# Recommender tower on one core: the top layers once for two blocks, new orders, ten gathers earlier

## The chip, the core and the metric

One core of a Trainium2 chip runs the whole kernel. The metric is the device time of one execution in microseconds (us). Three runs of the kernel before gave 2480.16, 2481.14 and 2483.42 us; the median is 2481.14 us. A difference of about 0.2% (5.0 us) is what a measurement of this kernel can tell from no change.

## The reference

2048 samples have 39 fields each. A field's id picks a row of 16 numbers from its own table, so a sample becomes x0 with 39 rows and 16 columns. Three layers follow, cut here to their core:

```python
e = stack([tbl_f[ids[:, f]] for f in range(39)], axis=1)         # 2048 x 39 x 16
for idx, (W, b) in enumerate([(w0, b0), (w1, b1), (w2, b2)]):    # 128 outputs each
    z = relu(einsum('bhd,bkd,hks->bsd', x0, xk, W) + b)
    # layers 0 and 1: the first 64 outputs are the next xk, the last 64 go to "direct"; layer 2: all go
logit = sum(concatenate(direct, axis=1), axis=-1)                # over the 16 columns: 256 per sample
h = relu(concatenate([logit, dense_ctx], axis=1) @ W_top1 + b_top1)   # 272 -> 512
h = relu(h @ W_top2 + b_top2)                                         # 512 -> 256
y = h @ W_top3                                                        # 256 -> 1
```

Everything is in 32-bit floats.

## The kernel before

**Blocks and steps.** The 2048 samples are 16 blocks of 128. A block is worked in 4 steps (k = 0 to 3) of 4 of the 16 columns, so that a tile has 128 samples x 4 columns = 512 elements on its free axis. Each layer multiplies x0 rows with xk rows elementwise, in pairs of tiles (1024 elements), and TensorE (PE) multiplies these products with the weights and sums them in one PSUM bank per layer.

**Three kinds of product.** VectorE (DVE) makes every product (`multiply`, L726). A pair of kind F stays in plain 32-bit floats and needs 4 matmul records of double length. Pairs of kind P and D are split into a high part (ScalarE, ACT, L583 and L588) and a remainder, "low": for P the remainder is made by GpSimd (POOL, L475), for D by DVE itself (L754). Such a pair needs 4 matmuls with the high part and 2 with the low part. The strings in `VECTOR` (L35) are DVE's order: F, D and P are products, `l` is a D remainder. Per step these are 24 products and 7 D remainders on DVE, 9 P remainders on POOL.

**Orders written out by hand.** `TENSOR` (L44) is PE's order in a step: `Hh3` is segment H (first part of layer 2), high part, pair 3; `1l6` is segment 1 (layer 1), low part, pair 6; T is the last part of layer 2. The segments 0 and 1 that run in a step belong to the next step, since layers 0 and 1 are one step ahead of layer 2. The words without such a code are tasks that happen only in some steps: `dense` and `half0`, `half1` at k = 2 (a transpose of the dense inputs and of the next block's gathered rows), `top1` at k = 1, `top2` and `top3` at k = 3. `SCALAR_AT` and `POOL_AT` (L51, L64) say after how many high parts or remainders of a segment ACT and POOL do their tasks, for example `finish2` and `add01`, the sums over the columns. `SLOTS` (L79) says how many gathers POOL issues after each of the 36 remainders of a block: 9, 12, 8 and 10 in the four steps.

**Gathers.** One gather is one indirect DMA issued by POOL for one field of 128 samples (L465), 39 a block. The last 16 in a block already belong to the block after the next (`EARLY`, from slot 22 on). The prologue gathers all of block 0. In body 0 POOL issues all 39 fields of block 1 and 16 of block 2; the 39 are spread over the slots before slot 19 and the early ones follow from slot 22. Before the first of them POOL waits for the ids of block 1 (`load_ids(1)`, L405 in SyncE's, SP's, program).

**Top layers.** For each block but the last, `top1` (L858) makes 4 output tiles, each from two matmuls with 128 rows of `W_top1` and one with the 16 dense rows (L867, L868); ACT applies relu (L655); `top2` (L871) is 8 matmuls, `top3` (L879) two. All are 128 columns wide, 32-bit, and each matmul is two records in the trace. They, the transposes and the warm-up share one PSUM bank, `misc`. Block b's top layers run inside block b+1. Those of the last block are split: `last_top1` (L885) does what it can before `Th0` of the last step; the rest (L932 to L944) is the end of the kernel.

**Loop.** `run` (L318) writes out block 0, loops over blocks 1 to 14 with `engine.Fori`, and writes out block 15. Each engine has its own loop and its own copy of the code.

**Buffers between the engines.** Two F products, three P products, three P high parts and two P remainders, one D product in PSUM. POOL can therefore be at most two remainders ahead of PE.

Of the kernel before, what the change touches and what calls it, by code (L numbers as in the profile page):

```python
# [11 lines left out]
P = 128  # L12
# [25 lines left out]
    "H": "DPlDPlDFFl",  # L38
    "1": "PDPFlFDPlDPFl",
# [12 lines left out]
    "top2": ("H", 3),  # L52
    "top3": ("1", 4),
    "embD": ("1", 0),
    "top1": ("1", 5),
    "maps2": ("H", 2),
    "maps0": ("H", 5),
    "maps1": ("0", 1),
    "rep": ("T", 0),
    "half0": ("1", 2),  # L60
    "half1": ("1", 7),
    "dense": ("H", 2),
}
POOL_AT = {  # L64
    "finish2": ("H", 1),
    "add01": ("H", 0),
    "add2": ("H", 1),
# [3 lines left out]
EARLY_FIELDS = 32  # L71
WARM = 10
# [35 lines left out]
def build(nc, ins, y_out):  # L108
# [3 lines left out]
    with ExitStack() as ctx:  # L112
# [35 lines left out]
        denseT_y = sb("denseT_y", [HALF + 1, P])  # L148
# [6 lines left out]
        zsum = sb("zsum", [P, 2, P])  # L155
# [3 lines left out]
        h1 = sb("h1", [P, 4, P])  # L159
        h2 = sb("h2", [P, 2, P])  # L160
# [27 lines left out]
        s_tr = sem("s_transposed")  # L188
        s_trout = sem("s_transposes_read")
# [26 lines left out]
        s_top = sem("s_top_psum")  # L216
        s_topr = sem("s_top_read")
# [119 lines left out]
        def _(sp):  # L337
# [54 lines left out]
            sp.wait_ge(s_trout, 1)  # L392
            write_chunk(0, 0, 0)
            sp.wait_ge(s_x0w[0], 16)
# [6 lines left out]
            sp.wait_ge(s_trout, 2)  # L401
            write_x0(0, 1)
            sp.wait_ge(s_early, 16 * EARLY_FIELDS)
            sp.wait_ge(s_gather, gathered(0))
            load_ids(1)  # L405
# [5 lines left out]
            def body(b):  # L411
                for k in range(STEPS):
# [11 lines left out]
                    if k == 0:  # L424

                        wait_count(sp, s_tr, 3 * b + 2)
                        load_dense(b)
                    if k == 2 and not last(b):
                        sp.wait_ge(s_gather, gathered(b + 1))
                        load_ids(b + 2)  # L430
                        sp.wait_ge(s_trout, 3 * b + 4)
                        write_x0(b + 1, 0)
# [7 lines left out]
                    if k == 2 and not last(b):  # L440
                        sp.wait_ge(s_trout, 3 * b + 5)
                        write_x0(b + 1, 1)
# [3 lines left out]
                if not first(b):  # L446
                    sp.wait_ge(s_topr, 3 * b)
                    sp.dma_start(y_out[bass.ds(b * P - P, P), :].rearrange("n a -> a n"), y_sb[:, :]).then_inc(s_y, 16)

            run(sp, body)  # L450
            sp.wait_ge(s_topr, 3 * BLOCKS - 1)
            sp.dma_start(y_out[BATCH - P:BATCH, :].rearrange("n a -> a n"), y_sb[:, :]).then_inc(s_y, 16)
            sp.wait_ge(s_y, 16 * BLOCKS)
# [3 lines left out]
        def _(pool):  # L457
# [20 lines left out]
            def finish2(b):  # L478
# [8 lines left out]
                nc.gpsimd.tensor_tensor(zsum[:, 1, :], sum2[:, 0:P], sum2[:, P:2 * P], ALU.add).then_inc(s_z2, 1)  # L487
# [8 lines left out]
            def body(b):  # L496

                fields = [] if last(b) else list(range(0 if first(b) else EARLY, FIELDS)) + list(range(EARLY))
# [15 lines left out]
                def before_gathers(slot):  # L514

                    if first(b) and slot == 0:
                        pool.wait_ge(s_ids, 32)
                        pool.wait_ge(s_embD, 1)
                    if slot == EARLY_FROM and not last(b):
                        pool.wait_ge(s_ids, 16 * b + 48)  # L520
                        pool.wait_ge(s_embD, b + 2)

                def task(name, k):
                    if name == "finish2" and k == 0 and not first(b):
                        finish2(b - 1)
# [9 lines left out]
                    if name == "add01" and k == STEPS - 1:  # L535
# [4 lines left out]
                        nc.gpsimd.tensor_tensor(zsum[:, 0, :], sum01[:, 0:P], sum01[:, P:2 * P],  # L540
# [21 lines left out]
        def _(act):  # L562
# [57 lines left out]
            def fields_side_by_side(b):  # L620

                act.wait_ge(s_gather, gathered(b))
                wait_count(act, s_tr, 3 * b - 1)
# [3 lines left out]
            def transposed(b, g, n):  # L627

                act.wait_ge(s_tr, n)
                wait_count(act, s_x0w[g], 32 * b)  # L630
                nc.scalar.activation(x0T[:, g, :], misc[:2 * FIELDS, :], ACT.Copy).then_inc(s_trout, 1)
# [21 lines left out]
            def relu_top(dst, n, b_col):  # L653
                for m in range(n):
                    a = nc.scalar.activation(dst[:, m, :], misc[:, m * P:(m + 1) * P], ACT.Relu,  # L655
# [3 lines left out]
            def body(b):  # L659
                def task(name, k):  # L660
# [10 lines left out]
                    if name == "top3" and k == 3 and not first(b):  # L671
                        act.wait_ge(s_top, 3 * b)
                        wait_count(act, s_y, 16 * b - 16)
                        nc.scalar.activation(y_sb, misc[0:1, 0:P], ACT.Copy).then_inc(s_topr, 1)
                    if name == "embD" and k == 2 and not last(b):
                        fields_side_by_side(b + 1)
                    if name == "top1" and k == 1 and not first(b):
                        act.wait_ge(s_top, 3 * b - 2)
                        relu_top(h1, 4, bt1).then_inc(s_topr, 1)
                    if name == "dense" and k == 2:  # L680
                        act.wait_ge(s_tr, 3 * b + 3)
                        wait_count(act, s_top, 3 * b - 2)
                        nc.scalar.activation(denseT[:, :], misc[:D, 0:P], ACT.Copy).then_inc(s_trout, 1)
                    if name == "top2" and k == 3 and not first(b):
                        act.wait_ge(s_top, 3 * b - 1)
                        relu_top(h2, 2, bt2).then_inc(s_topr, 1)
                    if name.startswith("half") and k == 2 and not last(b):
                        g = int(name[4:])
                        transposed(b + 1, g, 3 * b + 4 + g)
# [14 lines left out]
            act.wait_ge(s_top, 3 * BLOCKS - 2)  # L704
            for m in range(4):
                nc.scalar.activation(h1[:, m, :], acc[:, 0, m * P:(m + 1) * P], ACT.Relu,
                                     bias=bt1[:, m:m + 1]).then_inc(s_h1, 1)
            act.wait_ge(s_top, 3 * BLOCKS - 1)
            relu_top(h2, 2, bt2).then_inc(s_topr, 1)
            act.wait_ge(s_top, 3 * BLOCKS)  # L710
            act.wait_ge(s_y, 16 * BLOCKS - 16)
            nc.scalar.activation(y_sb, misc[0:1, 0:P], ACT.Copy).then_inc(s_topr, 1)
# [3 lines left out]
        def _(dve):  # L716
# [66 lines left out]
            def body(b):  # L783
# [13 lines left out]
            nc.vector.tensor_tensor(zsum[:, 1, :], sum2[:, 0:P], sum2[:, P:2 * P], ALU.add).then_inc(s_z2, 1)  # L797
# [3 lines left out]
        def _(pe):  # L801
# [30 lines left out]
            def transposes(g):  # L832
# [5 lines left out]
                t.then_inc(s_tr, 1)  # L838

            for g in range(HALVES):  # L840
                pe.wait_ge(s_embD, 1)
                wait_count(pe, s_trout, g)
# [7 lines left out]
            pe.wait_ge(s_trout, 2)  # L850
# [7 lines left out]
            def top1(b):  # L858
                pe.wait_ge(s_trout, 3 * b + (5 if not last(b) else 3))
                pe.wait_ge(s_z01, b + 1)  # L860
                pe.wait_ge(s_z2, b + 1)
                pe.wait_ge(s_small, 64)
                wait_count(pe, s_topr, 3 * b)
                for m in range(4):
                    cols = slice(m * P, (m + 1) * P)
                    for t in range(2):
                        nc.tensor.matmul(misc[:, cols], wt1[:, t, cols], zsum[:, t, :], start=(t == 0), stop=False)  # L867
                    mm = nc.tensor.matmul(misc[:, cols], wt1d[:, cols], denseT[:, :], start=False, stop=True)  # L868
                mm.then_inc(s_top, 1)

            def top2(b):  # L871
                pe.wait_ge(s_topr, 3 * b + 1)
                for m in range(2):
                    for t in range(4):
                        mm = nc.tensor.matmul(misc[:, m * P:(m + 1) * P], wt2[:, t, m * P:(m + 1) * P], h1[:, t, :],  # L875
                                              start=(t == 0), stop=(t == 3))
                mm.then_inc(s_top, 1)

            def top3(b):  # L879
                pe.wait_ge(s_topr, 3 * b + 2)  # L880
                for t in range(2):
                    mm = nc.tensor.matmul(misc[0:1, 0:P], wt3[:, t:t + 1], h2[:, t, :], start=(t == 0), stop=(t == 1))  # L882
                mm.then_inc(s_top, 1)

            def last_top1(source):  # L885

                for m in range(4):
                    cols = slice(m * P, (m + 1) * P)
                    if source == "sum2":
                        mm = nc.tensor.matmul(acc[:, 0, cols], wt1[:, 1, cols], zsum[:, 1, :], start=False, stop=(m == 3))  # L890
# [108 lines left out]
```

## Time and profile before

| | |
|---|---|
| median of 3 runs | 2481.14 us |
| the profiled execution, its own time | 2481.22 us |
| its span in the profile | 2479.4 us (1.8 us lie around it) |
| busy: PE, DVE, POOL, ACT | 96%, 91%, 86%, 59% |
| DMA | 504.67 MB, mean 204 GB/s |
| granted TensorE clock | 0.997 of full |

PE busy is a modelled length (records overlap), so times of PE work are read from the starts of records that follow one another. The gap of about 0.3 us ahead of a gather ("issue") is not counted as busy, though POOL does nothing else then.

### The profile page before, as it was taken

How to read it: one execution, taken by the hardware profiler on the slowest of the kernel's cores; microseconds unless marked ns; L12 is line 12 of the kernel's file. 1: busy time of each engine (PE TensorE's matmuls, PEld its weight loads, DVE VectorE, ACT ScalarE, POOL GpSimd, SP SyncE). 2: the span in 40 equal slices, each digit the busy share in tenths (PEclk: the TensorE clock that was granted, in tenths of full speed). 3: DMA queues.
4: the chain of work that ended last, by engine and by line, in shares of the span. 5: the costliest groups of instructions: out<-in, count | busy, mean ns of one | idle time of the engine just before them, and what ended most of it. 6: DMA issues, size and time to landing. Idle time of an engine off the chain costs nothing.

```text
span 2479.4 us, 32883 instructions
## 1 busy us (share of the span) xinstructions
PE 2387.7 (96%) x8972; PEld 1624.7 (66%) x8972; DVE 2267.2 (91%) x2004; ACT 1459.4 (59%) x1738; POOL 2137.3 (86%) x1379
## 2 busy tenths in 40 slices
PE   0889999999999999999999999999999999999999
PEld 0556666666666666666666766666666666666666
DVE  1789999999999989999998999999999999999997
ACT  1456665665656656665655656656565665656654
POOL 6599999889988888998888988898898889988864
PEclk9999999999999999999999999999999999999999
DMA  2847666666756757666666756757666666756751
GB/s 91 287 156 232 224 201 200 205 214 204 252 181 203 240 166 230 217 201 205 205 218 200 229 190 191 243 189 231 215 200 208 205 215 204 252 173 198 243 176 49
DMA packets 277471, 504.67 MB, mean 204 GB/s; under 512 B 24737, under 2 KB 35505, under 8 KB 277185
## 3 DMA queue, kind: packets, MB, share of 16 engines
q1 hardware_dynamic: 256960, 499.02, 60.9%
q0 software_dynamic: 20480, 5.28, 1.6%
q8 instruction: 14, 0.23, 0.0%
q14 instruction: 17, 0.13, 0.0%
HBM read 478.66 MB, written 25.57 MB: 203 GB/s over the span
## 4 chain that ended last, share of the span: by engine, by line
PE 88%; POOL 7%; issue 3%; DMA 1%; DVE 1%; ACT 0%; POOLq 0%; SPq 0%; ACTq 0%
PE acc L827 84%; POOL loP L475 3%; POOL emb L465 3%; PE misc L867 1%; PE misc L875 1%; PE misc L868 1%; PE misc L836 1%; PE misc L882 0%; DMA rot<-x_scratch 0%; DVE zP L742 0%; DMA x_scratch<-x0T 0%; ACT hiD L588 0%; DVE zD L746 0%; DVE loD L754 0%; DMA emb<-in_tbl,ids_sb 0%
## 5 line engine op out<-in xcount | busy, mean ns | idle before, releaser
L475 POOL TENSOR_TENSOR loP<-zP,hiP 128x1024 fp32r<-128x1024 f32 (+1 forms) x576 | 1375.0, 2398 | 149.5 <-PE acc L827 94.2
L827 PE MATMUL acc<-zF,wF 128*128 128x512 f32 (+2 forms) x1920 | 902.1, 595 | 0.0
L583 ACT ACTIVATE hiP<-zP 128x1024 fp32r<-128x1024 f32 (+1 forms) x576 | 609.5, 1058 | 349.0 <-DVE zP L742 233.7
L588 ACT ACTIVATE hiD<-zD 128x1024 fp32r<-128x1024 f32 x448 | 459.6, 1026 | 540.2 <-DVE zD L746 317.4
L465 POOL DMA_INDIRECT emb<-in_tbl,ids_sb x640 | 608.5, 951 | 168.9 <-issue 150.0
L754 DVE TENSOR_TENSOR loD<-zD,hiD 128x1024 fp32r<-128x1024 f32 x448 | 548.0, 1223 | 76.1 <-ACT hiD L588 70.3
L827 PEld LDWEIGHTS acc<-zF,wF 128*128 128x128 f32 (+2 forms) x1920 | 361.3, 189 | 285.1 <-issue 247.4
L827 PE MATMUL acc<-hiP,wL 128*128 128x512 f32 (+1 forms) x1152 | 530.6, 461 | 3.4 <-ACT hiP L583 3.4
L827 PE MATMUL acc<-hiP,wH 128*128 128x512 f32 (+1 forms) x1152 | 454.2, 394 | 0.0
L827 PE MATMUL acc<-loP,wH 128*128 128x512 f32 (+1 forms) x1152 | 408.2, 436 | 19.7 <-POOL loP L475 19.6
L827 PE MATMUL acc<-hiD,wL 128*128 128x512 f32 x896 | 403.1, 450 | 4.4 <-ACT hiD L588 4.3
L827 PE MATMUL acc<-hiD,wH 128*128 128x512 f32 x896 | 350.9, 392 | 0.0
L827 PEld LDWEIGHTS acc<-loP,wH 128*128 128x128 f32 (+1 forms) x1152 | 213.3, 188 | 125.5 <-issue 55.6
L827 PE MATMUL acc<-loD,wH 128*128 128x512 f32 x896 | 283.6, 398 | 0.0
L827 PEld LDWEIGHTS acc<-hiP,wL 128*128 128x128 f32 (+1 forms) x1152 | 217.5, 189 | 90.4 <-issue 42.7
L827 PEld LDWEIGHTS acc<-hiP,wH 128*128 128x128 f32 (+1 forms) x1152 | 218.0, 189 | 88.0 <-issue 46.0
L746 DVE TENSOR_TENSOR zD<-bcB,xk 128x1024 f32<-128x1024 f32 x192 | 235.3, 1225 | 8.4 <-ACT xk L602 4.0
L827 PEld LDWEIGHTS acc<-hiD,wL 128*128 128x128 f32 x896 | 168.6, 188 | 68.8 <-issue 30.3
L827 PEld LDWEIGHTS acc<-hiD,wH 128*128 128x128 f32 x896 | 168.8, 188 | 62.2 <-issue 30.1
L742 DVE TENSOR_TENSOR zP<-rot,rep_or_xk 117x1024 f32<-117x1024 f32 x128 | 155.3, 1213 | 48.9 <-DMA rot<-x_scratch 46.9
L827 PEld LDWEIGHTS acc<-loD,wH 128*128 128x128 f32 x896 | 165.6, 189 | 37.2 <-issue 3.4
L742 DVE TENSOR_TENSOR zP<-bcA,rep_or_xk 128x1024 f32<-128x1024 f32 x128 | 155.6, 1215 | 25.4 <-ACT rep_or_xk L602 25.2
(73 smaller groups left out, 2142.7 us busy)
## 6 DMA issues: line engine op xcount, KB each, us to landing
bcB<-x_scratch SPq DMA_DIRECT2D x192, 1024.0 KB, 5.4
bcA<-x_scratch SPq DMA_DIRECT2D x128, 1024.0 KB, 7.9
rot<-x_scratch SPq DMA_DIRECT2D x64, 1792.0 KB
x_scratch<-x0T SPq DMA_DIRECT2D x64, 390.0 KB
rep<-x_scratch SPq DMA_DIRECT2D x192, 78.0 KB
emb<-in_tbl,ids_sb POOLq DMA_INDIRECT x640, 2.4
bcA<-in_w_rows SPq DMA_DIRECT2D x2, 1280.0 KB, 9.1
wt<-in_W_top SPq DMA_DIRECT2D x2, 512.0 KB, 10.9
```

The costliest lines, as they stand in the source:

```text
L465: pool.indirect_dma_start(emb[:, field, :], None, ins[f"tbl_{field}"][:, :], bass.IndirectOffsetOnAxis(ap=ids_sb[:, field:field + 1], axis ...
L475: nc.gpsimd.tensor_tensor(loP[:rows, n % RPL, :, :], zP[:rows, n % RPZ, :, :], hiP[:rows, n % RPH, :, :].bitcast(F32), ALU.subtract).then_ ...
L583: nc.scalar.activation(hiP[:rows, n % RPH, :, :], zP[:rows, n % RPZ, :, :], ACT.Copy).then_inc(s_hiP, 1)
L588: nc.scalar.activation(hiD[:rows, n % RDH, :, :], zD[:rows, :, :], ACT.Copy).then_inc(s_hiD, 1)
L742: nc.vector.tensor_tensor(zP[:rows, n % RPZ, 0:tiles, :], x0, xk, ALU.mult).then_inc(s_mulP, 1)
L746: nc.vector.tensor_tensor(zD[:rows, 0:tiles, :], x0, xk, ALU.mult).then_inc(s_mulD, 1)
L754: nc.vector.tensor_tensor(loD[:rows, n % RDL, :, :], zD[:rows, :, :], hiD[:rows, n % RDH, :, :].bitcast(F32), ALU.subtract).then_inc(s_loD, 1)
L827: mm = nc.tensor.matmul(acc[:, layer, :], w, x, start=begin and t == 0, stop=end and t == len(terms) - 1)
L836: t = nc.tensor.transpose(misc[:2 * FIELDS, j * P:(j + 1) * P], embD[:, d:d + 2, :].rearrange("p e f -> p (e f)"), ident[:, :])
L867: nc.tensor.matmul(misc[:, cols], wt1[:, t, cols], zsum[:, t, :], start=(t == 0), stop=False)
L868: mm = nc.tensor.matmul(misc[:, cols], wt1d[:, cols], denseT[:, :], start=False, stop=True)
L875: mm = nc.tensor.matmul(misc[:, m * P:(m + 1) * P], wt2[:, t, m * P:(m + 1) * P], h1[:, t, :], start=(t == 0), stop=(t == 3))
```

## The change

- The top layers run once for two blocks, in even blocks from block 2 on (`has_tops`), 256 columns wide. `top1` is cut in two tasks, `top1a` at k = 0 and `top1b` at k = 1. The last two blocks' top layers stand at the end.
- `zsum`, `denseT_y`, `h1` and `h2` have 256 columns. One pair of semaphores, `s_misc` and `s_miscr`, counts every use of the bank `misc` in order (`misc_use`); a use waits for the read of the use before.
- `run` writes out blocks 0 and 1, loops over pairs of blocks (6 rounds, blocks 2 to 13), and writes out blocks 14 and 15.
- The orders of DVE, PE, ACT and POOL and the slots are new. `finish2` moves from behind the first remainder of segment H to behind the second of segment 1; `add01` and `add2` move by one remainder.
- The ids of block 1 are loaded right after the first x0 chunk is written, and POOL issues 10 of block 1's gathers (the second block's) ahead of its first remainder. Body 0 has 10 fewer.
- The result is written 256 samples at a time.

```diff
 VECTOR = {
     "0": "PFPF",
-    "H": "DPlDPlDFFl",
-    "1": "PDPFlFDPlDPFl",
+    "H": "DPlDPFlDFl",
+    "1": "PDFPlFDPlPDFl",
     "T": "PDFl",
 }
...
-    "0h0 top1 top2 0h1 0h3 dense 0l0 Hh0 Hh1 Hh2 Hl0 0h2 0l2 Hl2 Hh3 Hh4 Hh5 Hl1 top3 half0 Hl4 Hh6 "
-    "1h1 1h3 1h0 Hl3 1h4 1h2 1l0 1l1 1h6 1h5 half1 1l5 1l2 1h9 1h7 1l6 1l7 1h8 1l8 Th2 Th0 Tl0 Th1 "
-    "Tl1"
+    "0h0 dense 0h1 0h3 0l0 Hh0 Hh1 Hl0 0h2 Hh2 top2 0l2 Hh4 Hh3 Hl2 top1b half0 Hl1 Hh6 Hh5 Hl5 1h0 "
+    "top3 Hl3 1h2 1h1 1h4 1l0 1h3 1l1 1h5 1h6 half1 1l3 1l5 1h7 top1a 1h8 1l8 1l6 1h9 1l7 Th0 Th2 "
+    "Tl0 Th1 Tl1"
...
 POOL_AT = {
-    "finish2": ("H", 1),
-    "add01": ("H", 0),
-    "add2": ("H", 1),
+    "finish2": ("1", 2),
+    "add01": ("H", 1),
+    "add2": ("H", 2),
 }
...
+AHEAD_FIELDS = 10
...
 SLOTS = [
-    2, 1, 0, 2, 1, 0, 0, 0, 3,
-    2, 0, 1, 2, 4, 1, 0, 0, 2,
+    2, 1, 0, 2, 2, 0, 0, 0, 2,
+    3, 0, 1, 2, 2, 1, 0, 0, 3,
     2, 0, 0, 0, 4, 0, 0, 2, 0,
-    1, 2, 1, 1, 0, 2, 0, 0, 3,
+    0, 2, 1, 2, 0, 2, 0, 0, 3,
 ]
...
         def run(engine, body):
-            body(0)
-            with engine.Fori(1, BLOCKS - 1) as b:
-                body(b)
-            body(BLOCKS - 1)
+            for b in range(2):
+                body(b, b)
+            with engine.Fori(1, BLOCKS // 2 - 1) as pair:
+                for h in range(2):
+                    body(2 * pair + h, h)
+            for h in range(2):
+                body(BLOCKS - 2 + h, h)
...
+        def has_tops(b, h):
+
+            return h == 0 and not first(b)
...
-            sp.wait_ge(s_trout, 1)
+            sp.wait_ge(s_miscr, 1)
             write_chunk(0, 0, 0)
+            sp.wait_ge(s_early, 16 * EARLY_FIELDS)
+            sp.wait_ge(s_gather, gathered(0))
+            load_ids(1)
             sp.wait_ge(s_x0w[0], 16)
             load_rot(0, 0)
...
+            pool.wait_ge(s_ids, 32)
+            pool.wait_ge(s_embD, 1)
+            for f in range(AHEAD_FIELDS):
+                gather(f)
             for seg in "01":
                 for i in range(COUNT["P"][seg]):
                     low(Ahead(), seg, i)
...
+            def top1(b, tiles):
+                for n, m in enumerate(tiles):
+                    cols, out = slice(m * P, (m + 1) * P), misc[:, n * 2 * P:(n + 1) * 2 * P]
+                    for t in range(2):
+                        nc.tensor.matmul(out, wt1[:, t, cols], zsum[:, t, :], start=(t == 0), stop=False)
+                    mm = nc.tensor.matmul(out, wt1d[:, cols], denseT[:, :], start=False, stop=True)
+                mm.then_inc(s_misc, 1)
...
+                    else:
+                        nc.tensor.matmul(bank[:, both], wt1[:, 0, cols], zsum[:, 0, :], start=(m % 2 == 0), stop=False)
+                        nc.tensor.matmul(bank[:, both], wt1d[:, cols], denseT[:, :], start=False, stop=False)
+                        nc.tensor.matmul(bank[:, column:column + P], wt1[:, 1, cols], zsum[:, 1, 0:P], start=False,
+                                         stop=False)
...
+                if name == "top1a" and k == 0 and has_tops(b, h):
+                    previous, sums = in_registers(pe, misc_use(b, h, name) - 1, b)
+                    pe.wait_ge(s_miscr, previous)
+                    pe.wait_ge(s_z01, sums)
+                    pe.wait_ge(s_z2, sums)
+                    pe.wait_ge(s_small, 64)
+                    top1(b, (0, 1))
```

## Rows read from the trace of the kernel before

**Rows 1.** The page: busy time of each engine and its share of the span.
```profile
PE 2387.7 (96%) x8972; PEld 1624.7 (66%) x8972; DVE 2267.2 (91%) x2004; ACT 1459.4 (59%) x1738; POOL 2137.3 (86%) x1379
```

**Rows 2.** Waits of PE: us in total, times, longest us.
```profile
PE acc L827 <- POOL loP L475: 19.6, 14, 3.5
```

**Rows 3.** The chain that ended last: start, us, what (top2, first and last of 14).
```profile
368.91 1.79 PE misc L875 x16
...
2303.48 1.78 PE misc L875 x16
```

**Rows 4.** Stages, block 4's steps: us; busy PE, PEld, DVE, ACT, POOL; clock; DMA.
```profile
702.69:737.66 34.97, 34.97 (x128) 23.72 (x127) 34.59 (x32) 21.21 (x25) 32.50 (x23) 1.00 0.63 206
737.66:776.87 39.21, 39.21 (x152) 26.97 (x150) 35.86 (x32) 23.19 (x29) 35.16 (x23) 1.00 0.60 194
776.87:812.87 36.00, 36.00 (x137) 24.39 (x135) 35.68 (x33) 24.31 (x30) 32.54 (x20) 1.00 0.75 237
812.87:850.37 37.50, 37.50 (x148) 25.68 (x146) 34.97 (x31) 21.89 (x27) 32.60 (x23) 1.00 0.63 209
```

**Rows 5.** The timeline, DVE: the first product of two steps on end.
```profile
697.58 1.21 DVE L742 TENSOR_TENSOR zP<-rot,rep_or_xk 117x1024 f32<-117x1024 f32 x1
...
733.08 1.21 DVE L742 TENSOR_TENSOR zP<-rot,rep_or_xk 117x1024 f32<-117x1024 f32 x1
```

**Rows 6.** The timeline, POOL and then PE: a step's first remainder and its use.
```profile
702.76 2.40 POOL L475 TENSOR_TENSOR loP<-zP,hiP 117x1024 fp32r<-117x1024 f32 x1
...
706.58 0.95 POOL L465 DMA_INDIRECT emb<-in_tbl,ids_sb  x1 [0.30 <-issue]
...
713.47 1.27 POOL L482 TENSOR_TENSOR sum<-sum,dir 128x512 f32<-128x512 f32 x1
...
716.05 2.38 POOL L475 TENSOR_TENSOR loP<-zP,hiP 128x1024 fp32r<-128x1024 f32 x1
...
705.79 0.80 PE L827 MATMUL acc<-loP,wH 117*128 117x512 f32 x1
```

**Rows 7.** The timeline, PE: start, us, line, what (top1; then an F pair).
```profile
590.91 0.61 PE L867 MATMUL misc<-zsum,wt 128*128 128x128 f32 x4
...
595.03 1.12 PE L827 MATMUL acc<-zF,wF 117*128 117x512 f32 x2
...
693.26 1.88 PE L827 MATMUL acc<-zF,wF 128*128 128x512 f32 x4
694.58 0.79 PE L827 MATMUL acc<-hiD,wL 128*128 128x512 f32 x1
```

**Rows 8.** ACT by line and shape: count, busy us, mean ns, idle before.
```profile
L655 ACT ACTIVATE h<-misc,columns 128x128 f32<-128x128 f32 x92 | 26.8, 364 | 1.4 <-PE misc L938 1.4
```

**Rows 9.** Stages, block 0's steps 0 to 2, cut at PE's starts.
```profile
99.94:138.58 38.64, 35.95 (x128) 23.33 (x126) 36.49 (x33) 24.16 (x28) 34.45 (x25) 1.00 0.59 187
138.58:184.94 46.36, 37.63 (x127) 24.55 (x126) 36.16 (x32) 22.41 (x25) 41.32 (x31) 0.96 0.52 167
184.94:222.69 37.75, 36.54 (x137) 24.32 (x136) 35.12 (x32) 23.36 (x29) 35.09 (x22) 1.00 0.71 225
```

**Rows 10.** The timeline at the start: SP, POOL and then PE.
```profile
55.26 0.40 SPq L370 DMA_DIRECT2D x_scratch<-x0T  x1
59.67 1.16 SPq L350 DMA_DIRECT2D rep<-x_scratch  x3
...
71.11 4.68 POOL L475 TENSOR_TENSOR loP<-zP,hiP 117x1024 fp32r<-117x1024 f32 x2 [19.41 <-ACT hiP L583]
...
75.79 0.80 PE L827 MATMUL acc<-loP,wH 117*128 117x512 f32 x1
```

**Rows 11.** The chain that ended last: the first small load.
```profile
0.76 1.88 DMA ids_sb<-in_ids
```

**Rows 12.** The timeline, POOL: one of five held gathers.
```profile
889.91 0.94 POOL L465 DMA_INDIRECT emb<-in_tbl,ids_sb  x1 [5.83 <-issue]
```

**Rows 13.** DMA queues, first 410 us: packets, MB, share of 16 engines.
```profile
q8 instruction: 10, 0.16, 0.2%
```

More of the change, by code:

```diff
@@ L424, in body @@
                     if k == 0:
-                        wait_count(sp, s_tr, 3 * b + 2)
+                        if not first(b):
+                            sp.wait_ge(s_misc, misc_use(b - 1, 1 - h, "dense"))
                         load_dense(b)
@@ L494, in _, with body @@
                     low(Ahead(), seg, i)
-            def body(b):
-                fields = [] if last(b) else list(range(0 if first(b) else EARLY, FIELDS)) + list(range(EARLY))
+            def body(b, h):
+                fields = [] if last(b) else list(range(AHEAD_FIELDS if first(b) else EARLY, FIELDS)) + list(range(EARLY))
                 late_slots, late = sum(n > 0 for n in SLOTS[:LATE_SLOTS]), len(fields) - EARLY
@@ L670, in task @@
                         rep_to_psum(st.steps() + 2, st)
[L671 to L674, printed above, removed]
+                    if name == "top1a" and k == 0 and has_tops(b, h):
+                        act.wait_ge(s_misc, misc_use(b, h, "top1a"))
+                        relu_top(h1, (0, 1), bt1).then_inc(s_miscr, 1)
@@ new lines, in task @@
+                    if name == "top1b" and k == 1 and has_tops(b, h):
+                        act.wait_ge(s_misc, misc_use(b, h, "top1b"))
+                        relu_top(h1, (2, 3), bt1).then_inc(s_miscr, 1)
+                    if name == "top2" and k == 3 and has_tops(b, h):
+                        act.wait_ge(s_misc, misc_use(b, h, "top2"))
+                        relu_top(h2, (0, 1), bt2).then_inc(s_miscr, 1)
+                    if name == "top3" and k == 3 and has_tops(b, h):
+                        written, read = in_registers(act, misc_use(b, h, "top3"), 8 * b - 16)
+                        act.wait_ge(s_misc, written)
+                        wait_count(act, s_y, read)
+                        nc.scalar.activation(y_sb, misc[0:1, 0:2 * P], ACT.Copy).then_inc(s_miscr, 1)
@@ L675, in task @@
                     if name == "embD" and k == 2 and not last(b):
[L676 to L679, printed above, removed]
+                        fields_side_by_side(b, h)
                     if name == "dense" and k == 2:
-                        act.wait_ge(s_tr, 3 * b + 3)
-                        wait_count(act, s_top, 3 * b - 2)
-                        nc.scalar.activation(denseT[:, :], misc[:D, 0:P], ACT.Copy).then_inc(s_trout, 1)
@@ L871, in top2 @@
[L871 to L890, printed above, removed]
-                    else:
-                        nc.tensor.matmul(acc[:, 0, cols], wt1[:, 0, cols], zsum[:, 0, :], start=(m == 0), stop=False)
-                        nc.tensor.matmul(acc[:, 0, cols], wt1d[:, cols], denseT[:, :], start=False, stop=False)
-                if source == "sum2":
-                    mm.then_inc(s_top, 1)
@@ L897, in task @@
-            def task(name, b, k):
-                if name == "top1" and k == 1 and not first(b):
-                    top1(b - 1)
-                if name == "top2" and k == 3 and not first(b):
-                    pe.wait_ge(s_trout, 3 * b + (5 if not last(b) else 3))
-                    top2(b - 1)
-                if name == "top3" and k == 3 and not first(b):
-                    top3(b - 1)
+            def top1(b, tiles):
+                for n, m in enumerate(tiles):
+                    cols, out = slice(m * P, (m + 1) * P), misc[:, n * 2 * P:(n + 1) * 2 * P]
[3 more added lines that the diff above has]
+                mm.then_inc(s_misc, 1)
@@ new lines, in misc_free, with task @@
+            def misc_free(b, h, name):
+                pe.wait_ge(s_miscr, misc_use(b, h, name) - 1)
+            def task(name, b, h, k):
+                if name == "top1a" and k == 0 and has_tops(b, h):
+                    previous, sums = in_registers(pe, misc_use(b, h, name) - 1, b)
[4 more added lines that the diff above has]
+                    top1(b, (0, 1))
+                if name == "top1b" and k == 1 and has_tops(b, h):
+                    misc_free(b, h, name)
+                    top1(b, (2, 3))
+                if name == "top2" and k == 3 and has_tops(b, h):
+                    misc_free(b, h, name)
+                    for m in range(2):
+                        for t in range(4):
+                            mm = nc.tensor.matmul(misc[:, m * 2 * P:(m + 1) * 2 * P], wt2[:, t, m * P:(m + 1) * P],
+                                                  h1[:, t, :], start=(t == 0), stop=(t == 3))
+                    mm.then_inc(s_misc, 1)
+                if name == "top3" and k == 3 and has_tops(b, h):
+                    misc_free(b, h, name)
+                    for t in range(2):
+                        mm = nc.tensor.matmul(misc[0:1, 0:2 * P], wt3[:, t:t + 1], h2[:, t, :], start=(t == 0),
+                                              stop=(t == 1))
+                    mm.then_inc(s_misc, 1)
@@ L919, in body @@
+                    pe.wait_ge(s_embD, copied)
+                    pe.wait_ge(s_miscr, previous)
+                    transposes(int(name[4:]))
+            def body(b, h):
                 for k in range(STEPS):
@@ L922, in body @@
                         if is_tail(b, k) and name == "Th0":
-                            pe.wait_ge(s_trout, 3 * b + 3)
+                            pe.wait_ge(s_miscr, LAST_USE)
                             pe.wait_ge(s_z01, BLOCKS)
-                            last_top1("sum01 and dense")
+                            pe.wait_ge(s_z2, BLOCKS - 1)
+                            last_top1("all but sum2 of the last block")
                         if name[0] not in LAYER:
-                            task(name, b, k)
+                            task(name, b, h, k)
                         elif st.has(name[0]):
```

173 lines of the change are left out of this document (85 added, 88 removed).

## The prediction

> **What bounds the kernel now.** First the page's busy times [rows 1]: PE is busy 96% of the span, DVE 91%, POOL 86%, so PE leads, but narrowly. Then PE's waits [rows 2]: only 19.6 us on POOL's remainders. Then the chain [rows 3]: 14 top2 pieces from 368.91 to 2303.48 us are 13 periods, 1934.6 us in all. A period without trouble is the sum of four steps [rows 4]: 34.97 + 39.21 + 36.00 + 37.50 = 147.68 us, times 13 = 1919.8 us. So 14.8 us of trouble are in the loop, and the rest is even.
>
> The four steps show what lies in each. A step without extras takes PE 34.97 us (k = 0). At k = 1 top1 adds 4.24, at k = 2 the transposes 1.03, at k = 3 top2 (1.79 [rows 3]) and top3 add 2.53. Top layers thus cost 6.8 us a block, on PE's own path.
>
> Now the other engines in the same steps. DVE repeats a step in 35.50 us at k = 0, with hardly a wait [rows 5]: no faster than PE's bare step. POOL's work in a step is nine remainders of 2.39 us, 9, 12, 8 and 10 gathers of 0.95 and a gap of 0.16 to 0.30 ahead of each that does not count as busy, and sums of 2.6, 1.3, 2.6 and 3.8 us (adds of 1.3, finish2 2.58 [rows 6]): 34.7, 37.0, 33.5 and 37.1. By the four rows it is 132.8 us busy and 39 gaps of about 0.23, 141.8 a block. PE without top layers needs 147.68 - 6.77 = 140.9. **So a block without top layers has three engines level within 1%.** This is what the change creates in every odd block.
>
> **The change, part by part.** The profiled execution took 2481.2 us (span 2479.4 and 1.8 around it), 0.1 over the median; the sum starts there.
>
> (a) Top layers inline. A 128-column record follows the last after 1.79/16 = 0.112 us [rows 3]; a 512-column F record after 0.43 (three intervals and the start of the next group in 1.32 [rows 7]). Both fit 0.21 per 256 columns. Between the neighbours of top1 [rows 7] stand four tiles; of each one's 4.24/4 = 1.06 us six records are 0.67, the other 0.39 is the two changes between 128 and 16 rows. At 256 columns a tile is 6 x 0.214 + 0.39 = 1.68, four 6.7 against 8.5 for two blocks; top2 is 3.4 against 3.6, top3 (four records and 0.30 of row changes) 1.15 against 1.46. A pair saves 2.15 us; seven pairs, 15.0. Block 14's 6.7 leave the loop for the end: together -21.7.
>
> (b) Ahead of `Th0` of the last step, 16 narrow records become 16 wide and 8 narrow: 4 x (4 x 0.102 + 2 x 0.112) = +2.5. Nothing covers it, since PE's end is what DVE's sums follow.
>
> (c) The end: 16 top2 records at 0.214 instead of 0.112 add 1.6, four of top3 0.4. ACT's read of 128 columns takes 0.364 us [rows 8]; at 256 it is at most twice that, and I take +0.1 each for the five that nothing hides; h1 starts 0.4 earlier, after half the matmuls. Sum +2.1.
>
> (d) Start. Block 0's three steps took 38.64, 46.36 and 37.75 us [rows 9] where PE's work is 34.97, 34.97 and 36.00: 16.8 lost, about 2.4 of it at the first products, the rest while POOL issues 39 gathers between remainders. Ten gathers are 10 x (0.95 + 0.30) = 12.5 us of POOL [rows 6]. They move to where POOL waits 19.41 us for its first remainder at 71.11 [rows 10]. The ids' load follows the x0 write at 55.26 on SP; a small load lands after 1.9 us [rows 11], at worst behind the x0 write, which had landed when SP went on at 59.67 [rows 10]. So the gathers run from 57.9-60 to 70.4-72.5. PE uses the first remainder at 75.79 and it takes 2.4: it may start at 73.4. Covered. SP's extra issue lies in its own wait up to 59.67; the gathers' bytes may slow the rot load by a few tenths. POOL in body 0 then needs some 110 us for three steps of 105.9, so about 3 us stay: -11 (bounds -8 and -12.5).
>
> (e) Held gathers. Five times a gather's issue is held, once by 5.83 us [rows 12]; the five carry the 14.8 us. The number stays. At 39 gathers a block three of them fall into even blocks, where PE has 3.4 us more at k = 0 and covers part, two into odd ones, where nothing does: -4.5 (-9 to +2).
>
> (f) Odd blocks. I count POOL's work between the first and the eighth remainder of a step by the new slots against PE's new order (hi 0.92, lo 0.46, F 1.72 a pair: 26.5 us). At k = 1: seven remainders 16.7, nine gathers 10.8, add01 1.3: 28.8, 2.3 too much. At k = 3: 16.7 + 8.4 + 3.8 of sums = 28.9, 2.4 too much; k = 0: 1.2 too much (finish2, 2.58 from 713.47 to 716.05 [rows 6], now comes late in the step), k = 2 gives back 2. POOL's lead must carry these. It is 0.63 us in the step now without extras (remainder ended 705.16, used 705.79 [rows 6]); behind an even block it can grow, as two remainders are buffered. With a lead of 2 to 3 the loss is 0.5 to 2.8 us a block; I take 1.6, times seven odd blocks: +11 (+3.5 to +20). DVE's new string has one `l` directly ahead of a D less, so its 35.5 shrinks a little and its lead of 5.1 us (697.58 to PE's 702.69 [rows 4, 5]) covers the rest: 0. top1a's new wait on finish2 has about 1 us in hand: 0.
>
> (g) The jump back. PE's instructions come in packets of 16 KB: ten in the first 410 us [rows 13], while the prologue, block 0, and block 1's first round ran; then none until 2370 us, though the loop ran 13 more rounds. Code of one block is held on the engine. The new round is two blocks, twice that code. No row shows a jump to code no longer held. Bounds: 0 if it is still held; else a load's 1.9 us [rows 11] plus a packet's time (0.2% of 16 engines x 410 us / 10 = 1.3 us [rows 13]) = 3.2 per jump, five jumps. I take 2.6 each, nearer the upper end, because every packet in the trace came for code that ran for the first time, in sequence, and a jump cannot be in sequence: +13 (0 to +16). The Trainium skill (Runtime: NRT & Kernel Launch, Instruction fetch mechanics) says that an engine holds 32 KiB of code, PE 128 KiB or 2048 instructions, fetched sequentially, and that a taken branch out of that window waits for a DMA. By it the present round fits, as the trace agrees, and the new one, over 2,200 on PE, does not: the sum with +13; without the rule's effect it would be 13 lower. No row here shows such a stall.
>
> Sum: -21.7 + 2.5 + 2.1 - 11 - 4.5 + 11 + 13 = -8.6: **2472.6 us**.
>
> **The rivals.**
> - *The double round is held* (or its fetch hides in DVE's lead): no (g), 2459.6 us. For it: no packet in 13 rounds; against: twice the code.
> - *POOL's lead is not kept* (ends slower). If in odd blocks the lead stays at the 0.63 us seen now, the counts of (f) cost 0.5, 1.7, 0.7 and 1.9 in the four steps, 4.8 a block, 33 instead of 11: 2494.6 us. It decides once the lead at an odd block's k = 1 is under about 1.5 us. For it: POOL's 141.8 against 140.9; against: POOL waited for PE in the steps with top layers, so it has room to run ahead.
> - *The ten gathers do not do what they are for*: block 0's remaining 29 and the 16 early ones still starve PE, or the ids land late; 3 of 11 us come: 2480.6 us. For it: POOL's 110 us against 105.9 in those steps.
>
> **How the numbers follow.** Chances: the sum 0.45, held round 0.25, lead lost 0.15, start without gain 0.15. A measurement tells 0.2%, 5.0 us, from no change: faster is below 2476.2, slower above 2486.2. The sum's own range is 2464 to 2481; some 0.7 of it lies below 2476.2. Faster: 0.45 x 0.7 + 0.25 + 0.15 x 0.2 = 0.60; slower: 0.15 x 0.7 + a little of the others = 0.16; same 0.24. The range 2455 to 2489 takes in the held round with its bounds and half of the lost lead.
>
> **What would show it.** (a) Period of two blocks: 152.3 and 142.5 us plus a jump; wide records 0.21 apart. (d) Gathers between 58 and 72 us, block 0's second step near 37. (f) PE waiting on POOL's remainders at k = 1 to 3 of odd blocks, 1.6 us a block. (g) Instruction packets all through the loop, and PE, DVE and ACT idle for 2 to 3 us together once per 295 us. Wrong if odd blocks take over 146 us, if no packets appear, or if block 0 still loses over 10 us.

## The result, and the profile after

The changed kernel takes 2500.8 us (median of 4 runs, 2496.8 to 2502.8) against 2481.3 us before in the same comparison: a ratio of 1.0076, 95% interval 1.0063 to 1.0089. It is 19.5 us slower where 8.6 us faster was forecast, and it lies above the range. The profiled execution took 2501.1 us (span 2499.3). First the page of the changed kernel: the span, the busy times, and the two queues that carry instructions.

```profile
span 2499.3 us, 31162 instructions
...
PE 2387.9 (96%) x8628; PEld 1597.1 (64%) x8628; DVE 2260.5 (90%) x2004; ACT 1455.0 (58%) x1682; POOL 2137.7 (86%) x1379
...
q8 instruction: 81, 1.33, 0.2%
q14 instruction: 91, 0.75, 0.1%
```

The busy times of PE, DVE, ACT and POOL are those of [rows 1] to within 7 us, and PE's weight loads (PEld) take 28 us less: no engine has more to do. PE even has 344 matmuls less, and its busy time did not fall. The mean granted clock did: 0.992, against 0.997 before. And code comes throughout: between 410 and 2370 us the queue of [rows 13] carries 69 packets where it carried none before.

The waits, of PE over the whole span and of DVE from 410 to 2300 us (us in total, times, longest):

```profile
PE acc L858 <- ACT hiP L610: 21.3, 7, 4.4
PE acc L858 <- POOL loP L500: 17.3, 13, 4.4
```
```profile
DVE zP L773 <- issue: 11.1, 5, 2.5
```

PE's wait for POOL's remainders is no longer than before [rows 2], so POOL's lead is not what was lost. New are a wait at a step's first matmul and one of DVE's that nothing in the profile releases ("issue"), five times: the loop's jumps back. The two steps around the first jump, by PE's starts (the stretch and its length; busy time and count of PE, PEld, DVE, ACT and POOL; granted clock; DMA share; GB/s):

```profile
649.72:689.42 39.70, 35.33 (x127) 23.39 (x127) 37.04 (x33) 23.37 (x26) 36.04 (x25) 1.00 0.67 228
689.42:729.40 39.98, 39.98 (x139) 26.68 (x140) 33.39 (x31) 20.49 (x25) 30.54 (x20) 0.96 0.59 186
```

The first holds 4.37 us in which PE stands. The second is busy from end to end, yet longer than the 38.3 us that such a step takes elsewhere, and its clock is 0.96. The timeline there, PE and then DVE (start, us, line, what):

```profile
684.24 0.62 PE L858 MATMUL acc<-loD,wH 128*128 128x512 f32 x2
689.23 0.79 PE L858 MATMUL acc<-hiP,wL 117*128 117x512 f32 x1 [4.37 <-ACT hiP L610]
689.82 0.63 PE L858 MATMUL acc<-hiP,wH 117*128 117x512 f32 x1
...
679.91 1.23 DVE L785 TENSOR_TENSOR loD<-zD,hiD 128x1024 fp32r<-128x1024 f32 x1
683.32 1.22 DVE L773 TENSOR_TENSOR zP<-rot,rep_or_xk 117x1024 f32<-117x1024 f32 x1 [2.19 <-issue]
```

And PE in stretches of one microsecond (length, PE busy and count, granted clock, DMA share, GB/s):

```profile
688.00:689.00 1.00, 0.00 (x0) 1.00 0.10 34
689.00:690.00 1.00, 0.77 (x2) 0.53 0.08 17
690.00:691.00 1.00, 1.00 (x4) 0.50 0.28 18
691.00:692.00 1.00, 1.00 (x3) 0.50 0.62 131
692.00:693.00 1.00, 1.00 (x3) 0.76 0.99 371
693.00:694.00 1.00, 1.00 (x5) 1.00 1.06 413
```

PE stood, and then ran at the lower of its two levels (0.50, 1.2 GHz) before it was back at 2.4 GHz. What is missing there from full speed is 0.47 + 0.50 + 0.50 + 0.24 = 1.71 us; with the 4.37 idle, 6.1 us. The same two steps without a loop (first experiment) take 34.95 + 38.32 = 73.27 us against 79.68: **6.4 us for this jump**. By the same count the five jumps cost 6.4, 7.0, 3.7, 6.2 and 6.9 us, 30.1 together; the third falls beside a held gather, which the run without a loop has there too. The two profiled executions differ by 31.5 us. PE's record of the branch itself lasts 6.1 to 6.8 us at each of the five, and 0.2 in the kernel before.

The start came out nearly as forecast. POOL's first gather ahead and its first remainder, then block 0's three steps:

```profile
60.24 0.94 POOL L490 DMA_INDIRECT emb<-in_tbl,ids_sb  x1 [8.41 <-DMA ids_sb<-in_ids]
...
72.44 4.66 POOL L500 TENSOR_TENSOR loP<-zP,hiP 117x1024 fp32r<-117x1024 f32 x2
```
```profile
98.38:134.90 36.52, 36.13 (x127) 23.35 (x127) 35.98 (x33) 22.18 (x25) 32.24 (x21) 1.00 0.56 177
134.90:175.18 40.28, 36.20 (x127) 23.30 (x127) 37.16 (x34) 23.55 (x27) 36.77 (x26) 1.00 0.65 212
175.18:211.86 36.68, 36.40 (x136) 24.26 (x136) 34.37 (x31) 23.37 (x28) 33.94 (x21) 1.00 0.69 204
```

Against [rows 9] that is 122.75 - 113.48 = 9.3 us less, and POOL's first remainder starts 1.3 us later than in [rows 10], as the prediction allowed. Only the second step, 40.3 us, stayed over the "near 37" that was expected of it.

### The profile page after: what moved, and what is told of

Same layout as the page of the kernel before. It is cut to its first block, busy times and chain, and to the rows that moved or that the text cites. A ratio compares the mean times of both kernels' runs of the same rounds, so it can differ in the third digit from the quotient of the medians.

```text
span 2499.3 us, 31162 instructions
## 1 busy us (share of the span) xinstructions
PE 2387.9 (96%) x8628; PEld 1597.1 (64%) x8628; DVE 2260.5 (90%) x2004; ACT 1455.0 (58%) x1682; POOL 2137.7 (86%) x1379
## 4 chain that ended last, share of the span: by engine, by line
PE 63%; POOL 14%; issue 11%; DVE 6%; ACT 3%; DMA 2%; DVEq 0%; SPq 0%; POOLq 0%; ACTq 0%
PE acc L858 59%; POOL loP L500 7%; POOL emb L490 6%; DVE zD L777 2%; DVE zF L770 2%; DVE zP L773 1%; DVE loD L785 1%; PE misc L893 1%; DMA rot<-x_scratch 1%; PE misc L932 1%; ACT hiP L610 1%; PE misc L894 1%; DMA x_scratch<-x0T 1%; ACT xk L629 1%; PE misc L867 0%
## 5 line engine op out<-in xcount | busy, mean ns | idle before, releaser
L858 PE MATMUL acc<-hiP,wL 128*128 128x512 f32 (+1 forms) x1152 | 480.9, 417 | 25.4 <-ACT hiP L610 21.3
L858 PE MATMUL acc<-loP,wH 128*128 128x512 f32 (+1 forms) x1152 | 458.8, 479 | 18.5 <-POOL loP L500 17.3
L858 PE MATMUL acc<-loD,wH 128*128 128x512 f32 x896 | 278.0, 391 | 0.0
L858 PEld LDWEIGHTS acc<-hiD,wL 128*128 128x128 f32 x896 | 168.8, 188 | 67.5 <-issue 31.5
```

The lines of the kernel that those rows point to most:

```text
L858: mm = nc.tensor.matmul(acc[:, layer, :], w, x, start=begin and t == 0, stop=end and t == len(terms) - 1)
```

## The experiments

Theories. 1: the double round's code is not held, and each jump back costs 6.4 us (1a: by TensorE's own stop; 1b: the stops of the other engines set the time as well). 2: POOL's lead or the new orders lose the time. 3: loading code all the way costs by itself. 4, on the held gathers: a hold runs in time from an earlier gather, so remainders put between cover it. Ratios are to the kernel before, on the same chip in the same comparison, with 95% intervals. The kernel before itself measured 2481.3 us beside the changed kernel and 2483.2, 2482.9 and 2482.7 beside the experiments, so a difference between two times that were not taken beside each other is open by up to 2 us.

**All blocks written out.**

```diff
-            for b in range(2):
-                body(b, b)
-            with engine.Fori(1, BLOCKS // 2 - 1) as pair:
-                for h in range(2):
-                    body(2 * pair + h, h)
-            for h in range(2):
-                body(BLOCKS - 2 + h, h)
+            for b in range(BLOCKS):
+                body(b, b % 2)
```

> The changed kernel with all sixteen blocks written out one after the other: no loop, hence no jump back. Theory 1 (code of a round isn't held, and each of the five jumps back costs 6.4 us, not the 2.6 us of the prediction): 2500.8 - 5 x 6.4 = about 2469 us (2464 to 2475), and the two blocks around each former jump as long as any other pair (152.4 and 142 us). Theory 2 (the new orders take POOL's lead, so that odd blocks or the steps with a held gather set the time): within 4 us of 2500. Theory 3 (code loaded all the way takes DMA time from loads and gathers, loop or not): 2500 or more, with steps of 0.5 us longer all over.

Measured: 2466.1 us, ratio 0.9934 (0.992 to 0.9947). Without its loop the change gains, and theories 2 and 3 fall for the 35 us between the two medians. A pair of blocks without a held gather (6 and 7), by PE's starts:

```profile
986.25:1024.59 38.34, 38.34 (x139) 25.55 (x138) 35.16 (x32) 22.29 (x27) 34.36 (x23) 1.00 0.65 216
1024.59:1062.89 38.30, 38.30 (x139) 25.65 (x138) 36.25 (x33) 23.44 (x28) 33.38 (x23) 1.00 0.57 184
1062.89:1098.85 35.96, 35.96 (x136) 24.43 (x135) 34.46 (x32) 23.37 (x29) 33.15 (x20) 1.00 0.73 227
1098.85:1138.40 39.55, 39.55 (x147) 26.93 (x146) 35.87 (x32) 23.48 (x28) 33.22 (x24) 1.00 0.62 210
1138.40:1173.32 34.92, 34.92 (x127) 23.71 (x126) 34.69 (x32) 21.18 (x25) 32.68 (x22) 1.00 0.64 207
1173.32:1208.88 35.56, 35.48 (x127) 23.45 (x126) 35.30 (x32) 21.82 (x25) 32.68 (x22) 1.00 0.64 211
1208.88:1245.23 36.35, 36.21 (x136) 24.31 (x135) 34.81 (x32) 23.75 (x29) 34.29 (x21) 1.00 0.73 228
1245.23:1280.19 34.96, 34.96 (x127) 23.70 (x126) 34.70 (x31) 21.24 (x24) 31.82 (x23) 1.00 0.68 225
```

The even block takes 152.15 us and the odd one 141.79; forecast were 152.3 and 142.5.

**The control: the kernel before, written out** (the same edit of its `run`).

> The kernel before with all sixteen blocks written out, no loop: the control. Theory 1: its loop over single blocks was held and its 13 jumps cost 0.2 us each, so 2478 to 2482 us, as before, though its code now has to be loaded all the way. Theory 3 (loading code all the way costs by itself): 2490 or more. If unrolling gains 20 us here too, the gain of the changed kernel unrolled isn't the jump of the pair loop.

Measured: 2485.2 us, ratio 1.0014 (1.0004 to 1.0023), between the two answers (2478 to 2482, and 2490 or more) and far nearer the first. Writing out gains nothing where the loop's code was held, and code that streams in all the way costs next to nothing.

**The kernel before, its loop over pairs** (the `run` of the changed kernel, nothing else).

> The kernel before, its body unchanged, with its loop rolled over pairs of blocks (two blocks ahead, six rounds of two, two behind). Theory 1: five taken jumps at 6.4 us on top of 2481: 2513 us (2505 to 2518). Theory 2 (the loss comes from the new orders or the 256-column top layers): 2481, no change.

Measured: 2512.3 us, ratio 1.0118 (1.0103 to 1.0134). The loss can be made without the wide top layers, the new orders or the gathers ahead.

**The jump announced.**

```diff
-            with engine.Fori(1, BLOCKS // 2 - 1) as pair:
+            with nc.Fori(1, BLOCKS // 2 - 1, engines=bass.OrderedEngineSet([engine.engine]),
+                         hint_back_edge=True) as pair:
```

> The changed kernel with the loop's branch announced to each engine at the head of every round, so that the code at the jump's target can be loaded ahead. Theory 1, if the announcement works: most of 5 x 6.4 us back, 2470 to 2482 us, and the branch records of PE near 0.2 us. If the announcement does nothing: 2500. Theory 2: 2500 either way, also with short branch records.

Measured: 2478.2 us, ratio 0.9984 (0.9975 to 0.9993); PE's branch records are 0.34 to 0.47 us. PE's timeline at the jump that took 4.37 us above:

```profile
686.29 0.62 PE L859 MATMUL acc<-loD,wH 128*128 128x512 f32 x2
686.75 0.39 PE L859 MATMUL acc<-hiP,wL 117*128 117x512 f32 x1
```

No gap, and 0.39 us a matmul where the jump left 0.63. Some 12 us stay between the medians, 6.7 between the two profiled executions. Of these 6.7, 4.3 lie in the steps around the five jumps. DVE's steps in odd blocks also start 35.6 to 36.0 us apart, at places without a jump too, against 35.4 written out; what that costs, and the rest, was not settled.

**The loop over four blocks.**

```diff
-            with engine.Fori(1, BLOCKS // 2 - 1) as pair:
-                for h in range(2):
-                    body(2 * pair + h, h)
+            with engine.Fori(0, BLOCKS // 4 - 1) as four:
+                for h in range(4):
+                    body(4 * four + 2 + h, h % 2)
```

> The changed kernel with its loop over four blocks instead of two: three rounds, two taken jumps instead of five, at a round twice as long. Theory 1 (the price is per jump): 2466 + 2 x 6.4 = 2479 us (2475 to 2483). If the price grows with the length of the round, that is with the code to be loaded again: 2466 + 2 x 13 = 2492. If the loop costs once, by being a loop: 2500.

Measured: 2487.7 us, ratio 1.0010 (1.000 to 1.002), 21.6 above the written-out run: between the first two answers. The two jumps take 6.9 and 7.6 us in the steps around them, 14.5 together; the other 7 lie scattered and were not settled. What the trace adds is which engines stop. From the branch to the next record:

```
                    kernel before   loop over pairs      loop over fours
                    records / us    records / us         records / us
DVE                  271 / 0.31      547 / 2.8 to 3.4    1092 / 3.1
ACT                  269 / 0.26      523 / 2.4 to 2.5    1042 / 2.4 to 2.7
POOL                 177 / 0.28      349 / 0.26 to 0.29   693 / 2.3 to 2.4
SP                   150 / 0.26      296 / 0.26 to 0.32   589 / 5.8 to 6.7
```

In pairs DVE and ACT stop and POOL and SP don't; in fours these two stop as well. The Trainium skill (Runtime: NRT & Kernel Launch, Instruction fetch mechanics) gives 512 instructions as what most engines hold, 2048 for PE, and says that a taken branch out of that window waits for a DMA. The trace agrees on all four engines: every round of 523 records or more stops, every one of 349 or fewer doesn't. It agrees on PE: a round of 1228 records, weight loads included (kernel before), jumps in 0.2 us, one of 2360 (pairs) in 6.1 to 6.8 and one of 4718 (fours) in 6.3 and 6.8. PE's stop is no longer at twice the round.

**Whose stop counts.** TensorE alone written out, and then all but TensorE:

```diff
+            if engine.engine == mybir.EngineType.PE:
+                for b in range(2, BLOCKS - 2):
+                    body(b, b % 2)
+            else:
+                with engine.Fori(1, BLOCKS // 2 - 1) as pair:
...
```

(`!=` in the second).

> The changed kernel, its loop kept on DVE, ACT, POOL and SP, but TensorE's program written out, so that TensorE alone never jumps back. Theory 1a (TensorE's own reload is the price; the stops of DVE and ACT, 3.0 and 2.5 us in the changed kernel, lie beside other work): 2466 to 2472 us. Theory 1b (DVE's stop alone sets the time again, since it is as near to its bound in odd blocks as PE): 2466 + 5 x 3 = 2481, with steps of 3 us longer at the five jumps.

> The counterpart: TensorE keeps its loop over pairs, the other four engines are written out. Theory 1a: five times PE's idle at the jump (3.7 to 4.4 us) to the whole 6.4: 2485 to 2498 us. Theory 1b: the price of PE's jump alone is hidden in part, 2476 to 2485.

Measured: 2481.7 us (ratio 1.0001, 0.9991 to 1.001) and 2499.1 us (1.0069, 1.0052 to 1.0086). PE's stop alone makes nearly the whole loss, 33 us above the written-out run (1a had 2485 to 2498 for it, 1b 2476 to 2485); the stops of the others alone make 15.6, as 1b had it (2481; 1a had 2466 to 2472). So each theory is right about one of the two runs. The stops lie close together in time, and they do not add up. In the second kernel ACT and PE at the first jump:

```profile
683.85 1.06 ACT L614 ACTIVATE hiP<-zP 117x1024 fp32r<-117x1024 f32 x1 [2.42 <-DVE zP L777]
```
```profile
690.82 0.79 PE L862 MATMUL acc<-hiP,wL 117*128 117x512 f32 x1 [3.98 <-ACT hiP L614]
```

The profile puts PE's wait down to ACT's `hiP`, which ended at 684.91, 5.9 us before PE went on. That is how a stop for code looks in this view: a releaser that had long been done.

**Without the gathers ahead** (written out; `AHEAD_FIELDS = 0`, the waits for the ids and the rearranged fields back at slot 0 of block 0, SP's load of the ids back behind `write_x0(0, 1)`), **and the kernel before with this part alone.**

> The changed kernel unrolled, and without its ten gathers ahead: the waits for the ids of block 1 and for the rearranged fields stand behind the first remainder of block 0 again, and SP loads those ids where the kernel before did. If the prediction's term for the start holds (-11 us): 2466 + 11 = 2477 us (2474 to 2480), with block 0's second step near 46 us. If the ten gathers gain nothing (the prediction's last rival): 2466.

> The kernel before with this one part of the change: ten gathers ahead of the first remainders, and SP's load of the ids of block 1 earlier. Prediction's term: 2481.5 - 11 = 2470 us (2467 to 2474). Rival (the ten gathers are a shift of the same work): 2481.

Measured: 2475.7 us, 9.6 above the written-out run (ratio 0.9973, 0.9962 to 0.9984), and 2472.4 us, 10.5 below the kernel before (0.9957, 0.994 to 0.9973). The term for the start (-11) holds both ways.

**The old orders with the wide top layers** (written out): `VECTOR`, `TENSOR`, `SCALAR_AT`, `POOL_AT` and `SLOTS` of the kernel before, with `top1b` in TensorE's list where `top1` stood and `top1a` behind `1h7`.

> The changed kernel unrolled, with the orders of the kernel before (VectorE's, TensorE's, ScalarE's and POOL's, and the gathers' slots), the two halves of the new first top layer put where the old one stood and at the end of the first step. Prediction's terms (a) and (f): two of the old blocks less what the wide top layers save, 2 x 147.7 - 3.1 = 292.3 us for a pair, against 293.7 in the unrolled run: 2466 - 7 x 1.4 = 2456, and if the held gathers go back to the cost that they had, 2450. Rival (the new orders fit the wide top layers, the old ones don't): 2470 or more.

Measured: 2484.9 us, ratio 1.0010 (1.0001 to 1.002): the rival. The same pair of blocks takes 296.3 us instead of 293.9. Most of it is the odd block's second step, and PE's waits for remainders over the span grow from 17.6 to 28.2 us:

```profile
1185.79:1223.18 37.39, 35.80 (x128) 23.49 (x127) 36.40 (x33) 22.84 (x26) 34.48 (x23) 1.00 0.66 212
```
```profile
PE acc L853 <- POOL loP L495: 28.2, 31, 3.9
```

**The held gathers.** After the 145th gather and every 113th from there (258, 371, 484, 597) the next is issued late; [rows 12] shows one. In the first experiment a step lost 6.1, 6.2 and 6.3 us where nothing stood between it and the gather before, 2.4 where one remainder did, nothing where two did. At block 13's hold POOL itself idles only 3.2 us; the step loses 6.3 because PE waits 2.9 us and then runs at the low clock (0.92 over the step). So remainders were put between, in four blocks:

```diff
+MOVED = {5: [(8, 10)], 8: [(3, 5)], 11: [(0, 1), (0, 2)], 13: [(32, 34)]}
...
+                for at, to in MOVED.get(b, ()):
+                    slots[at], slots[to] = slots[at] - 1, slots[to] + 1
```

> The changed kernel unrolled, with POOL's order changed at four places only: where the gather that is held (after the 258th, 371st, 484th and 597th) followed the one before it with no remainder or one between, it comes two remainders later (in blocks 5, 8 and 13), or one later (block 11). Theory 4 (a hold runs in time from an earlier gather, so remainders of 2.4 us each put between cover it: with none between, the unrolled run lost 6.1, 6.2 and 6.3 us; with one, 2.4; with two, after the 145th, nothing): 2466 - 21 = 2445 us (2443 to 2453). Rival (the hold is a fixed stop of some 6 us of the gather itself, wherever it stands, and the place without a loss had slack): 2462 to 2468.

Measured: 2460.8 us, ratio 0.9910 (0.9893 to 0.9926), 5.3 below the written-out run instead of 21. Blocks 11 and 13 gave their loss back; in 5 and 8 the places were chosen badly (the gathers of the slot between came first, one remainder after), and block 8's first step even rose to 46.9 us, which was not explained. So the places were put right:

```diff
-MOVED = {5: [(8, 10)], 8: [(3, 5)], 11: [(0, 1), (0, 2)], 13: [(32, 34)]}
+MOVED = {5: [(8, 5)], 8: [(3, 1)], 11: [(0, 1), (0, 2)], 13: [(32, 34)]}
```

> The run before with its places put right. In the last run the gathers of the next slots stood between in blocks 5 and 8, so that only one remainder came between the held gather and the one before (idle 4.13 and 4.31 us there, against 0.31 and 0.32 in blocks 11 and 13, where two came between). Now the gather before the hold is put earlier: in block 5 by three slots (three remainders between), in block 8 by two (two between); blocks 11 and 13 as in the last run. Theory 4: block 5's second and third steps (76.3 us in the last run) back to 71.6, block 8's first (46.9) to 38.4 to 40: 2461 - 4.7 - 7.5 = 2449 us (2446 to 2454). Rival (the hold is a fixed stop): 2458 to 2466.

Measured: **2450.9 us, ratio 0.9877 (0.9861 to 0.9894)**, the fastest of all. POOL at block 8's hold, first written out and then here, and after that the step of block 5 with its hold, written out:

```profile
1294.19 0.96 POOL L485 DMA_INDIRECT emb<-in_tbl,ids_sb  x1 [0.16 <-issue]
1301.83 0.94 POOL L485 DMA_INDIRECT emb<-in_tbl,ids_sb  x1 [6.68 <-issue]
```
```profile
1283.47 0.95 POOL L486 DMA_INDIRECT emb<-in_tbl,ids_sb  x1 [0.30 <-issue]
1284.44 4.73 POOL L496 TENSOR_TENSOR loP<-zP,hiP 128x1024 fp32r<-128x1024 f32 x2
1291.26 0.96 POOL L486 DMA_INDIRECT emb<-in_tbl,ids_sb  x1 [2.10 <-issue]
```
```profile
873.58:915.28 41.70, 37.64 (x127) 25.43 (x126) 35.78 (x32) 22.12 (x25) 34.46 (x23) 0.92 0.56 183
```

Block 8's held gather starts 7.6, 7.7 and 7.8 us after the one before it with no, one and two remainders between: there the hold runs in time, and two remainders fill 4.73 us of it. It is not one length: in the written-out run the gathers stand 7.2 us apart at block 5's hold, 5.9 at block 11's and 4.2 at block 13's. What holds them stays open. Where nothing fills it, PE too stands and then runs at the low clock (0.92 over the step); with the holds filled the mean clock rises from 0.994 to 0.999.

## Why the prediction was wrong

**The jump (g) is the step that failed.** The mechanism was named and is right: the double round is not held, packets come all through the loop, PE, DVE and ACT each stop at each of five jumps, POOL and SP don't. Its size was wrong: 13 us were forecast ("I take 2.6 each", at most 3.2), and 2500.8 - 2466.1 = 34.7 us were measured, 30.1 of them in the steps around the jumps. The ceiling was built as one load's latency and one packet's time, and idle time alone. PE does wait for one packet, of 1.0 to 1.1 us. But at the five jumps that packet starts only 1.0 to 1.6 us after PE's last queued matmul has ended (3.7 to 4.3 after the branch began), and the branch ends 1.3 to 1.5 us after the packet: PE stands 3.7 to 4.4 us. Why the packet starts no earlier was not settled: in all five PE's queued work had just run out, and the DMA engines were busy with loads (share 1.0 to 1.1). The second part of the price was no term at all: after the stop, PE runs its next matmuls at half its clock, which is worth 1.6 to 1.7 us at four of the jumps and 2.7 at the third. The bound "0 to +16" was taken for both ends of an unknown, though no row showed a jump to code not held, and so nothing held the upper end. The prediction did give a slower end 0.16, but nearly all of it to a lost lead, which is not what happened.

**The held gathers (e) failed too.** -4.5 was forecast; the written-out run loses some 21 us to four holds, against the 14.8 before, so +6. The count by even and odd blocks looked in the wrong place: a hold in an even block (the eighth, 6.2 us) cost as much as in an odd one, and remainders put between took most of the loss away. POOL's own idle time did not grow: in front of the five gathers it is 18.9 us before and 18.8 written out, and in both kernels the same three follow the gather before with nothing between. What grew is what reaches PE: its waits for remainders at the holds add up to 8.7 us before and 11.2 written out, and the low clock around them to 6.8 us (two spells) and 17.1 (three), at half speed. As in (g), the clock had no term.

**What held.** Top layers inline (a) and odd blocks (f): 152.15 and 141.79 us against 152.3 and 142.5; PE loses 0.9 us an odd block, not 1.6, which is 5 us better over seven. The run with the old orders shows that the new ones keep it so small: with the old ones the rival of a lost lead begins to come true (+1.8 us at k = 1 of the odd block). One slip in (a) is too small to matter: its own pieces add up to 2.25 us a pair, not 2.15. The start (d): -9.6 and -10.5 measured for -11. The end (b, c): from the last step's start to the end 68.2 us against 65.3, with 2.5 of top layers gone from there, so +5.4 for +4.6.

With the measured sizes put in, 2472.6 + 21.7 for (g) + 10.7 for (e) - 5 for (f) = 2500.0, against 2500.8; the misses of (d), +1.4, and of (b, c), +0.8, would make it 2502.2. That is bookkeeping more than proof, since (g)'s 34.7 is itself the difference of two measured times. The rival *double round is held*, 2459.6, describes the written-out kernel (2466.1), apart from (e) and (f).

## What to carry to other kernels

Before a loop's body is made longer, count the instructions of a round on each engine: a round that outgrows what the engine holds pays at every jump back, here some 6 us, and the remedies are to write the loop out or to announce the jump (which gave back some 23 of the 35 us here). A stop of PE has two prices, its idle time and the low clock behind it; bound an unseen stop with both. Where a stop comes at a known place, as the held gathers do, put work of the same engine into it.

## What was not expected of the hardware

- PE's clock fell to half at the stops of 3.7 to 4.4 us at the jumps, and was back 3.1 to 5.3 us after PE went on (up to 5.8 in the run in which PE alone loops). Of the 6.4 us that the first jump costs, about a quarter is clock.
- Which engines stop at a jump follows the length of the round on each: 523 records and more stop, 349 and fewer don't; SP's stop in the loop over fours is the longest of the four in the table, 5.8 to 6.7 us.
- An announced jump takes PE 0.34 to 0.47 us, with no gap behind it, and code that streams in all the way costs 0.14% (0.04 to 0.23).
- The gathers that are issued late are, in every kernel here, among the five after the 145th and every 113th from there. At block 8's hold two remainders between take it from 6.68 to 2.10 us of POOL's time, while the two gathers stay 7.6 to 7.8 us apart.
